# A new order on every engine for the layers of an attention and feed-forward kernel, and the mask as two 64-column products

**Profiler page.** How to read it: one execution, slowest core, us unless ns; L and a number is a source line. 1 busy time by engine, 2 the same in 40 slices (tenths; PEclk the granted TensorE clock), 3 DMA queues, 4 the chain that set the end, 5 groups by cost and what they waited for, 6 DMA issues and landing times.

```text
span 485.4 us, 14593 instructions; the slowest of 8 cores (482.9 to 485.4 us)
## 1 busy us (share of the span) xinstructions
PE 448.8 (92%) x5158; PEld 367.6 (76%) x5158; DVE 432.7 (89%) x1238; ACT 399.4 (82%) x775; POOL 327.5 (67%) x299
## 2 busy tenths in 40 slices
PE   9847779999999999999999999999999999999975
PEld 7735668788788778778788778778878877878873
DVE  3789999999999999999999999999999999999744
ACT  3626769989899889999989999989899888888851
POOL 5467786885886875877876867867868775576300
PEclk9989999999999999999999999999999999999988
DMA  6632100271100360100351100450110410110100
GB/s 179 171 100 77 45 18 19 61 215 33 46 18 18 84 194 29 48 18 18 108 172 28 47 22 13 127 168 14 46 34 2 131 35 1 46 34 3 51 7 12
DMA packets 20403, 30.21 MB, mean 62 GB/s; under 512 B 2158, under 2 KB 12396, under 8 KB 19692
## 3 DMA queue, kind: packets, MB, share of 16 engines
q1 hardware_dynamic: 19532, 27.70, 19.5%
q10 hardware_dynamic: 800, 1.57, 1.2%
HBM read 18.00 MB, written 0.26 MB: 38 GB/s over the span
## 4 chain that ended last, share of the span: by engine, by line
PE 32%; DVE 29%; POOL 17%; issue 13%; ACT 6%; DMA 1%; DVEq 1%; SPq 0%; POOLq 0%; ACTq 0%
POOL rotated L1149 10%; POOL rotated L1137 6%; PE bank L451 5%; PE bank L421 5%; PE bank L380 4%; DVE turned L710 4%; DVE ssq L715 4%; DVE rotated L698 3%; PE bank L402 3%; PE bank L381 3%; PE bank L387 3%; DVE total L768 3%; ACT squares L968 2%; PE bank L433 2%; DVE hid L795 2%
## 5 line engine op out<-in xcount | busy, mean ns | idle before, releaser
L1149 POOL TENSOR_TENSOR rotated<-rotated,root_y 128x512 f32<-128x512 f32 x96 | 99.3, 1045 | 105.5 <-DVE root_y L612 101.7
L1137 POOL TENSOR_TENSOR rotated<-rotated,turned 128x512 f32<-128x512 f32 x96 | 123.1, 1283 | 0.7 <-DVE rotated L698 0.2
L968 ACT ACTIVATE squares<-bank 128x512 f32<-128x512 f32 x96 | 56.7, 594 | 26.9 <-PE bank L387 26.8
L380 PE MATMUL bank<-w_lo,xs_hi 128*128 128x512 f32 x144 | 65.9, 457 | 6.5 <-DVE rotated L698 5.6
L402 PE MATMUL bank<-ident,rotated 128*128 128x128 f32 x384 | 59.4, 280 | 10.0 <-POOL rotated L1149 9.9
L698 DVE TENSOR_TENSOR rotated<-bank,tab 128x512 f32<-128x512 f32 x96 | 65.6, 683 | 1.4 <-ACT squares L968 0.5
L890 ACT ACTIVATE pt<-bank 64x512 f32<-64x512 f32 x96 | 56.9, 592 | 11.2 <-PE bank L433 8.9
L710 DVE TENSOR_TENSOR turned<-bank,tab 128x512 f32<-128x512 f32 x96 | 63.3, 680 | 1.0 <-issue 0.5
L715 DVE TENSOR_REDUCE ssq<-squares 128x8 f32<-128x512 f32 x96 | 62.9, 676 | 0.0
L402 PEld LDWEIGHTS bank<-ident,rotated 128*128 128x128 f32 x384 | 42.9, 141 | 25.8 <-POOL rotated L1149 22.8
L451 PEld LDWEIGHTS bank<-pt,vring 128*64 128x64 f32 x1536 | 51.0, 137 | 14.2 <-issue 11.8
(11 more groups left out here) (116 smaller groups left out, 876.0 us busy)
## 6 DMA issues: line engine op xcount, KB each, us to landing
vring<-vring SPq DMA_DIRECT2D x48, 192.0 KB, 2.5
raw<-in_wqkv SPq DMA_DIRECT2D x5, 1536.0 KB, 8.6
wo<-in_wo SPq DMA_DIRECT2D x6, 512.0 KB, 6.2
w<-in_w SPq DMA_DIRECT2D x6, 341.0 KB
raw<-in_wqkv ACTq DMA_DIRECT2D x2, 768.0 KB, 9.1
vring<-vring SPq DMA_DIRECT2D x24, 64.0 KB, 2.3
qks<-in_qks SPq DMA_DIRECT2D x6, 128.0 KB, 3.3
w<-in_w SPq DMA_DIRECT2D x6, 128.0 KB
```

What stands on the lines that cost most here:

```text
L380: mm(dst[:], xh, w_lo[:, buf, cols], start=True, stop=False)
L1137: gp.tensor_tensor(x, x, turned[:, n % 2, s, :], ALU.add).then_inc((W.add_q, W.add_k)[s], 1)
L1149: gp.tensor_tensor(x, x, root_y[:, n % 2, HPC * s:HPC * s + HPC].unsqueeze(2).to_broadcast([128, HPC, DH]), ALU.mult).then_inc((W.norm_q, ...
```

**Starting point.**

| what | before |
|---|---|
| time, median of 3 runs | 487.18 us (486.76 to 488.27) |
| span of the profiled execution, slowest core | 485.4 us |
| TensorE (PE) busy | 448.8 us, 92% |
| VectorE (DVE) busy | 432.7 us, 89% |
| ScalarE (ACT) busy | 399.4 us, 82% |
| GpSimd (POOL) busy | 327.5 us, 67% |
| GpSimd idle before `norm` (L1149) | 105.5 us, of it 101.7 ended by VectorE's `root_y` (L612) |
| chain that ended last | PE 32%, DVE 29%, POOL 17%, issue 13%, ACT 6% |
| granted TensorE clock, mean | 0.989 of full speed |

**Reference program.**

```python
# attn_layer, 16 heads of 64, window 32
q, k, v = split(shift_tokens(x) @ Wqkv)            # 128 -> 3 * 1024
q, k = l2norm(q) * qs, l2norm(k) * ksc             # norm over the 64 of a head
q = q * cos * scale + rotate_half(q) * sin * scale
k = k * cos / scale + rotate_half(k) * sin / scale
sim = where(mask, -max, 8.0 * q_window @ k_two_windows)
x = (softmax(sim) @ v_two_windows) @ Wo + x
# ffn_layer, inner size 341
xn = (s - mean) / sqrt(var + 1e-5) * g + bln       # s = shift_tokens(x)
a, gate = split(xn @ W1 + b1)
x = a * gelu(gate) @ W2 + b2 + x
```

**Modification.** The loops of the four engines get a new order, with the lags renumbered to 0 to 4. Root steps of a unit's two halves now alternate or stand beside other work on VectorE. Several stages are cut into pieces that the order can place alone (`queries` and `probs_out` by half, `halo` out of `keys`, `softmax_inverse` out of `softmax_total`, `add_attention` and `add_ffn` by half, `ffn_out` by chunk, weight splits by chunk). The mask product moves out of `scores` into `mask` and becomes two products, each with 64 columns of the identity and its own 64 partitions of the result. The transposes of the second batch element's first rows move ahead of the loop on TensorE, and their copy on ScalarE; the splits of those rows stay in the loop. Of the four loops only the new lines are shown; the old ones stand above.

```diff
-        def halves(b, first, width):
-
-            for lo in (0, 64):
-                off = first + lo // 64
-                yield slice(lo, lo + 64), slice(off, off + width)
+        def half(e, first, width):
+
+            return slice(64 * e, 64 * e + 64), slice(first + e, first + e + width)
...
@@ -403,6 +401,13 @@
                                     rotated[:, n % 2, s, 128 * hp:128 * hp + 128], ident[:])
                 ins.then_inc(W.kt_done if s else W.qt_done, 1)
 
+            def mask(n):
+
+                wait(pe, W.centred, n)
+                for p in range(2):
+                    mm(p_s[64 * p:64 * p + 64, :], ident_b[:, 64 * p:64 * p + 64], wmask[:, n // CPU % TPB, :],
+                       start=True, stop=False, skip_group_check=True)
+
-                wait(pe, W.centred, n)
-                mm(p_s[:], ident_b[:], wmask[:, t, :], start=True, stop=False, skip_group_check=True)
...
-            def ffn_out(u):
-
-                wait(pe, W.v_out, turns["v"])
-                wait(pe, W.x_next, 2 * turns["out"])
-                turns["out"] += 1
-                for k, w in enumerate(FCH):
-                    wait(pe, gate_done[k], u + 1)
-                    ins = mm(p_v[:, 0:TILE], w2[0:w, (u // NT) % 2, k, :], hid[0:w, k, :],
-                             start=(k == 0), stop=(k == len(FCH) - 1))
-                ins.then_inc(W.w2_done, 1)
+            def ffn_out(u, c):
+
+                w = FCH[c]
+                if c == 0:
+                    wait(pe, W.v_out, turns["v"])
+                    wait(pe, W.x_next, 2 * turns["out"])
+                    turns["out"] += 1
+                wait(pe, gate_done[c], u + 1)
+                ins = mm(p_v[:, 0:TILE], w2[0:w, (u // NT) % 2, c, :], hid[0:w, c, :],
+                         start=(c == 0), stop=(c == len(FCH) - 1))
+                if c == len(FCH) - 1:
+                    ins.then_inc(W.w2_done, 1)
...
                     transpose(p_q[:, first:first + 64], X[rows, b, cols], ident[rows, rows]).then_inc(W.fin_tr, 1)
 
+            for i in range(UNITS + 4):
+                for u in at(i, 2):
                     probs_transposed(CPU * u)
+                for u in at(i, 4):
+                    ffn_out(u, 0)
+                    ffn_out(u, 1)
+                    ffn_out(u, 2)
+                for u in at(i, 2):
+                    mask(CPU * u + 1)
+                    scores(CPU * u + 1)
+                    attend(CPU * u)
+                for u in at(i, 0):
+                    project_high(CPU * u, 0)
+                    project_low(CPU * u, 0)
+                for u in at(i, 1):
                     project_high(CPU * u, 2)
                     project_low(CPU * u, 2)
                     transposes(CPU * u, 0)
+                for u in at(i, 0):
+                    project_high(CPU * u, 1)
+                for u in last_units(i, 4):
+                    finish(u)
+                for u in at(i, 0):
+                    project_low(CPU * u, 1)
+                for u in at(i, 1):
+                    transposes(CPU * u, 1)
                     project_high(CPU * u + 1, 2)
+                for u in at(i, 2):
+                    probs_transposed(CPU * u + 1)
+                for u in at(i, 0):
+                    project_high(CPU * u + 1, 0)
+                for u in at(i, 1):
+                    mask(CPU * u)
+                    scores(CPU * u)
+                for u in at(i, 3):
+                    rows_back(u)
+                for u in at(i, 0):
+                    project_low(CPU * u + 1, 0)
+                    project_high(CPU * u + 1, 1)
+                for u in at(i, 1):
                     project_low(CPU * u + 1, 2)
+                for u in at(i, 2):
...
        def _(dve):
...
+            for i in range(UNITS + 4):
+                for u in at(i, 1):
                     root(CPU * u, 5, 6)
+                for u in at(i, 1, 2):
+                    root(CPU * u + 1, 2, 3)
+                for u in at(i, 1):
                     root(CPU * u, 6, 7)
+                for u in at(i, 1, 2):
+                    root(CPU * u + 1, 3, 4)
+                for u in at(i, 1):
+                    root(CPU * u, 7, 8)
+                for u in at(i, 4):
+                    add_ffn(u, 0)
+                for u in at(i, 1, 2):
+                    root(CPU * u + 1, 4, 5)
+                for u in at(i, 1):
+                    root(CPU * u, 8, ROOT)
+                for u in at(i, 4):
+                    add_ffn(u, 1)
+                for u in at(i, 2):
+                    softmax_top(CPU * u + 1)
+                for u in at(i, 0):
+                    split_later_rows(u)
+                for u in at(i, 2):
                     softmax_centre(CPU * u + 1)
+                for u in at(i, 1, 2):
+                    root(CPU * u + 1, 5, 6)
+                for u in at(i, 1):
+                    rotate_cos(CPU * u + 1, 1)
+                for u in at(i, 2):
+                    softmax_total(CPU * u + 1)
+                for u in at(i, 1, 2):
+                    root(CPU * u + 1, 6, 7)
+                for u in at(i, 2):
+                    softmax_inverse(CPU * u + 1)
+                for u in at(i, 0):
+                    rotate_cos(CPU * u, 0)
+                    rotate_sin(CPU * u, 0)
+                    norms(CPU * u, 0)
+                    rotate_sin(CPU * u, 1)
+                for u in at(i, 1, 2):
+                    root(CPU * u + 1, 7, ROOT)
+                for u in at(i, 0):
+                    rotate_cos(CPU * u, 1)
+                    norms(CPU * u, 1)
+                for u in at(i, 1):
+                    softmax_top(CPU * u)
+                    softmax_centre(CPU * u)
+                for u in at(i, 3):
+                    normalise(u)
+                for u in at(i, 0):
+                    rotate_sin(CPU * u + 1, 0)
+                    root(CPU * u, 0, 1)
+                for u in at(i, 1):
+                    softmax_total(CPU * u)
+                for u in last_units(i, 4):
+                    finish(u)
+                for u in at(i, 0):
+                    norms(CPU * u + 1, 0)
+                for u in at(i, 1):
+                    softmax_inverse(CPU * u)
+                for u in at(i, 0):
+                    root(CPU * u, 1, 2)
+                    rotate_cos(CPU * u + 1, 0)
+                    root(CPU * u, 2, 3)
+                    rotate_sin(CPU * u + 1, 1)
+                for u in at(i, 2):
+                    add_attention(u, 1)
+                    add_attention(u, 0)
+                for u in at(i, 0):
+                    norms(CPU * u + 1, 1)
+                for u in at(i, 3):
+                    gate(u, 0)
+                    gate(u, 1)
                     gate(u, 2)
+                for u in at(i, 0):
+                    root(CPU * u, 3, 4)
+                for u in at(i, 0, 2):
+                    root(CPU * u + 1, 0, 1)
+                for u in at(i, 2):
                     variance(u)
+                for u in at(i, 0):
+                    root(CPU * u, 4, 5)
+                for u in at(i, 0, 2):
+                    root(CPU * u + 1, 1, 2)

         @block.scalar
...
        def _(act):
...
+            for i in range(UNITS + 4):
+                for u in at(i, 1):
                     square(CPU * u + 1, 1)
+                for u in at(i, 2):
+                    halo(CPU * u + 1)
+                    keys(CPU * u + 1)
+                    queries(CPU * u + 1, 0)
+                    queries(CPU * u + 1, 1)
+                for u in at(i, 4):
+                    gelu(u, 0)
+                    gelu(u, 1)
+                    gelu(u, 2)
+                for u in at(i, 3):
+                    ffn_squares(u)
+                for u in at(i, 2):
+                    probs_out(CPU * u, 1)
+                    probs_out(CPU * u, 0)
+                    split_next_weights(u, 0)
+                for u in at(i, 0):
                     split_later_rows(u)
+                for u in at(i, 2):
+                    exponents(CPU * u + 1)
+                for u in at(i, 0):
+                    square(CPU * u, 0)
+                for u in at(i, 1):
                     values(CPU * u)
+                    queries(CPU * u, 0)
+                    queries(CPU * u, 1)
+                for u in at(i, 0):
+                    square(CPU * u, 1)
+                for u in at(i, 1):
+                    halo(CPU * u)
                     keys(CPU * u)
+                for u in at(i, 2):
+                    split_next_weights(u, 1)
                     outputs(CPU * u)
+                for u in at(i, 3):
+                    scaled_rows(u)
+                for u in at(i, 2):
+                    probs_out(CPU * u + 1, 1)
+                    probs_out(CPU * u + 1, 0)
+                for u in at(i, 0):
+                    square(CPU * u + 1, 0)
+                for u in at(i, 1):
                     values(CPU * u + 1)
                     exponents(CPU * u)
```

(184 more changed lines are left out.)

32 lines of the change are left out of this document (5 added, 27 removed).

**Effect.** The edit cost 3.2% of the run time.

The changed kernel takes 503.09 us (503.0 to 503.45) beside 487.41 us for the kernel before on the same chip: a ratio of 1.0325 (1.0312 to 1.0339), 3.25% slower.

The account below looks back on a forecast made before the run. The prediction took both latency and load to count, the chain of waits running through root steps, GpSimd and TensorE, with no engine free. Its sum was 487.2 - 12 (handoffs) + 1 (first rows) = 476 us, range 465 to 489.

Parts of the forecast that it names:

- Taking away the handoffs: VectorE root steps: up to 14 handoffs of 0.12 us hidden per unit, taking up to 1.7 us per unit from VectorE.
- Only a third of it, 0.5 us, can be had: TensorE has almost no idle time, so about 0.5 us of 1.7 us per unit arrives, 12 us over 24 units.
- The mask halves run side by side and are neutral: TensorE's mask as two 64-column products: both halves together still take the 0.21 us that one takes now.
- The first rows ahead of the loop cost about 1 us once: Second batch element's first rows, moved ahead of the loop: perhaps 1 us added once.
- Slower, at 494 us, by a longer way from layer to layer or by mask halves in a row: Rivals: longer four-unit path between layers, or mask halves in sequence (10 us on TensorE); 494 us, chance of slower 0.17.

**Why the prediction was wrong.**

The forecast was 476 us (465 to 489) and faster; measured were 503.09 us beside 487.41, slower by 3.25%. The step that failed is the one that gave the root steps new places: the sum credited what the new neighbours save on VectorE and charged nothing for what GpSimd runs at those places. (A unit is 128 rows of one layer, 24 in all; its length is the distance from one layer norm to the next.)

- **The main cause, which the sum had no term for.** A small VectorE instruction with two inputs in SBUF, or root step 0, a `tensor_scalar` of 16 columns in SBUF, is held until the GpSimd instruction that is running ends. In the new order four of them per unit start while GpSimd works: root step 0 of the first half (0.16 us free, 1.27 us held), its first square (0.17, 0.60), in 13 of 20 units the second square of the other half (0.16, 0.66) and the split of the rows (0.28, 1.12). With these same places filled by reductions, which aren't held, at the same order and the same waits, the kernel took 459.38 us: taking the holds away gave back 43.7 us. That kernel leaves out a scale and a subtraction; with every form kept and only root steps 0 to 2 of the first half moved it took 485.56 us, 17.5 us less. And one held product of 16 columns per unit, added to the kernel before, cost 5.0 us against a reduction at the same place. The Trainium skill (SBUF — State Buffer, "Who interferes with whom") says that whichever starts second "fully blocks"; here VectorE was the second each time.
- **Taking away the handoffs, a root step that starts only 0.21 us after the one it needs, gives VectorE up to 1.7 us a unit: about right, seen only in a kernel without holds.** From their start to the next start, the 18 root steps of a unit took VectorE 3.55 us before, 3.84 in the changed kernel with its holds, and 2.00 with the holds away, 1.55 less than before (means of 16 units). The unit is then 16.52 us beside 17.93, 1.4 us less, and the kernel 5.7% faster than before; that is the whole new order without its holds, the handoffs weren't tried alone.
- **Only a third of it, 0.5 us, can be had, since TensorE is nearly full: mis-sized.** TensorE's 97.8% was no floor. Without the holds it was 99.9% busy with a unit 1.4 us shorter and the same products, and its busy time over the whole kernel was 433.0 us instead of 448.8: the waits had stretched it. A busy share of matmuls with modelled ends says little about what is left. (ScalarE's idle time, which entered no term, is 1.7 us a unit by its row, not about 1.6.)
- **The mask halves run side by side and are neutral: right here.** The scores start 0.24 us after the pair and 0.31 us after one product of 128 columns, and with the mask as one product again the kernel took 503.21 us. VectorE set the pace in both.
- **The first rows ahead of the loop cost about 1 us once: not seen.** On the slowest core the first layer norm starts 1.46 us later, 80.07 against 78.61 us. But over the eight cores it starts at 78.05 to 79.39 us before and at 77.27 to 80.07 after, 78.6 us on average in both. It wasn't tried by itself.
- **Slower, at 494 us, by a longer way from layer to layer or by mask halves in a row: the wrong rivals.** The side came true, but neither is the cause: at the same order and the same dependences 459.38 us were reached, and the halves don't run in a row. (Its 10 us for the mask on top of 487 would have been 497.)

The account: 487.4 us, less 28.0 for the order and the hidden handoffs together, plus 43.7 for the holds, is 503.1. Both terms come from the one kernel with reductions.

The kernel before held the warning. There the root ran in blocks of dependent steps, and none of steps 1 to 8 started beside a running GpSimd instruction between 100 and 400 us; GpSimd waited for the very result: 101.7 of its idle us were ended by the last root step. Those blocks looked like waste and were also shelter. The one instruction of this kind that did start beside GpSimd again and again, root step 0, showed the hold on a small scale: 16 of 34 lasted 0.28 to 0.29 us, the others 0.16 to 0.18. Pulling the two halves' steps apart spread them over stretches in which GpSimd works. Why the order placed them just there isn't settled by these runs; it takes very little, as root step 0 starts only 0.04 us after the GpSimd addition that holds it (267.17 and 267.13).

**What to carry to other kernels.**

Before small VectorE work is spread out, ask of each instruction whether it has two inputs in SBUF, or is a `tensor_scalar` within SBUF over several columns, and whether GpSimd runs at that moment: it then lasts until GpSimd's instruction ends, here 1.27 us where it would take 0.16. Put such work directly ahead of the instruction that GpSimd waits for, where it meets an idle GpSimd, or use a form that isn't held (a reduction, an input in PSUM). And when a hold is cured by moving an instruction later, look at who waits for its result. With the split of the rows moved behind two more instructions and a step that was held in its turn, TensorE waited for it, its granted clock then fell in seven units, and the kernel took 507.45 us.

**What the runs showed of the hardware.**

- Not every instruction within SBUF is held. In the kernel before, the reciprocal of 8 columns started beside a running GpSimd instruction 33 times of 33 and took 0.20 us, and a `tensor_scalar` of one column 17 times of 17 and took 0.14 us. Reductions and products with one input in PSUM weren't held either. One reciprocal and GpSimd beside it:

```profile
250.66 0.20 DVE L771 RECIPROCAL total<-total 128x8 f32<-128x8 f32 x1
250.10 1.28 POOL L1137 TENSOR_TENSOR rotated<-rotated,turned 128x512 f32<-128x512 f32 x1
```

- A hold ends with the single GpSimd instruction that is running, even when the next one follows at once: 0.46 us and not about 1.4 for a product of 16 columns placed 0.6 us into a pair of 2.05 us.
- GpSimd paid nothing when VectorE was held: its instructions lasted 1.04 and 1.28 us in both kernels.
- A reduction by product over a broadcast axis of two squares a tile of 16 columns in 0.177 us, as fast as a product free of holds (0.17 us), and wasn't held.
- At the start TensorE's granted clock stood at half, 1.2 GHz, for longer than before: up to 80 us for 17.1 us in all on six of the eight cores, against 10.2 us on seven of eight before. On the slowest core it fell at 26.74 us, within a stretch of 4.20 us in which TensorE stood idle ahead of the second batch element's first rows (columns as in the windows above). That stretch alone doesn't explain the difference: in the kernel before, the clock of the slowest core fell within one of 5.20 us and was back after 3.4 us.

```profile
25.00:30.00 5.00, 2.28 (x7) 1.93 (x8) 2.26 (x13) 1.00 (x3) 2.35 (x2) 0.67 0.01 2
30.00:35.00 5.00, 4.00 (x9) 1.88 (x7) 4.48 (x9) 1.55 (x3) 2.72 (x3) 0.50 0.65 170
35.00:40.00 5.00, 3.27 (x8) 1.93 (x8) 4.87 (x20) 1.79 (x3) 2.49 (x3) 0.50 0.38 145
```

What it cost isn't known; the first layer norm starts no later on average.
